# A GPS graph layer with routed experts: bias rows issued by SyncE, owner scatters first, dispatch in four groups

## The chip, the cores and the metric

The kernel runs on one core of a Trainium2 chip. The metric is the device time of one execution in microseconds.

## The reference

The layer takes 625 nodes of 512 numbers and 10,625 edges with three relation types, and has 16 experts. Cut to what matters:

```python
xn = layernorm(x)
xr = einsum('nd,rde->rne', xn, W_rel)                      # 3 relations
agg = segment_sum(xr[edge_type, src] + b_rel[edge_type], dst)
h_self = (xn @ W_self[node_type]) + b_self[node_type]      # 3 node types
gnn = relu(h_self + agg)
mix = linear_attention(xn; Wqkv, temperature) @ Wproj.T + bproj   # 8 heads
x = x + gnn + mix
xf = layernorm(x)
probs = softmax(xf @ switch_w.T + switch_b)
routes = argmax(probs); pos = place of the token within its expert
keep = pos < 46
y = buf[expert, pos] @ expert_w[expert].T + expert_b[expert]
out = x + where(keep, y[routes, pos], xf) * max(probs)
```

Each weight product is held to more than half precision by a high and a low 16-bit part.

## The kernel before, in words

Tokens stand in NT = 5 tiles of T = 125. One list, TASKS (from line 241), fixes the order in which PE, ACT and DVE take their tasks; each of the three engines runs through the same list. SP and POOL have programs of their own. Matrices follow one another in the list MATS (k, v, q, r0, p, r1, r2, s0, s1, s2, e0 to e15) through three stage buffers: SP loads matrix i when matrix i - 3 has been consumed (lines 570 to 591).

Matrices get ready in three ways. A *turn* is four transposes of PE (line 781) into one of three banks (tbank), emptied by ACT (high part, line 1036) and then DVE (low part, line 1161); e6 to e15 go this way. *direct* (r and s matrices) is a conversion by ACT (line 1063) and DVE (line 1314). *nat* (e0 to e5) is a conversion by ACT and DVE (lines 1072, 1325) followed by two DMA transposes that SP issues (turn_expert, lines 558 to 568); SP issues them when it comes to the matrix three further on, and waits for both before it loads that matrix. So e5's load waits for e2's pair, e6's for e3's, e7's for e4's and e8's for e5's.

Edges are sorted by destination and cut into 20 windows. For each window POOL builds one-hot rows of the destination (row_onehots, line 695; three buffers, so window w needs the products of window w - 3 done), DVE builds one-hot codes (line 1301), and PE multiplies them into a count matrix that ACT puts into at_sb (line 1110). Between windows PE runs the relation products (line 793), the self terms (jobs 0 to 6), the attention output (line 907) and the projection (y, line 924). The self terms are computed for tokens sorted by node type; POOL stores them to HBM (line 722) and gathers them back in token order (line 725) behind the last window's one-hots.

The aggregate (line 962) multiplies at_sb with xr, 30 products for each of five tiles. Rows 125 and 126 of at_sb and xr hold the biases of relations and node types: xr row 125 gets each relation's bias five times, row 126 the self bias, and at_sb row 126 the types. Fifteen DMAs write these rows (lines 729 to 737), and the first aggregate waits for all of them (line 954). Behind each aggregate come the second layer norm (dev), its transposes (lx), logits (lo), and turns of e6; then routing in two batches (cum, pos, route), which ends with the slots of the tokens (line 1514).

Dispatch (dp, line 995): PE multiplies tokens (high and low part, four chunks of 128) with slot one-hots, five products a task, here 8 experts x 48 slots = 384 columns. A task is dp(half, part, chunk), 16 in all. ACT empties it (line 1055), for half 0 and the low part DVE (line 1518). The tasks share tbank with the turns. Experts e (ex, line 1013): 8 products, ACT (line 1136) and DVE (line 1534), and after each odd one a scaling by the owner table's second column (line 1542), after which POOL adds the pair's rows to the output by an indirect DMA (line 769). Turns of later experts and the other half's dispatch are woven between. base(t) (lines 1522, 1526) adds to the output what the experts don't: dropped tokens and expert biases; it needs five gathers of bias rows by POOL (line 752, semaphore s_bt) and comes behind experts 0, 1 and 2. The owner table is written by five indirect scatters (line 757) and read back (line 762, s_own).

Of the kernel before, what the change touches and what calls it, by code (L numbers as in the profile page):

```python
# [5 lines left out]
def gps_layer_kernel(  # L6
# [34 lines left out]
    P = 128  # L41
    N, D = x.shape
    NE = src.shape[0]
    R = W_rel.shape[0]
# [6 lines left out]
    T = N // NT  # L51
# [28 lines left out]
    EH = EX // 2  # L80
# [4 lines left out]
    with ctx:  # L85
# [209 lines left out]
        beside = dispatch(1)  # L295
        TASKS += beside[0:1]
        for e in range(EX):
            later = (e + 1) // 2 - 1 + AHEAD
            other = turns(f"e{later}")[(1 - e % 2) * 2:][:2] if 1 <= e and later < EX else []
            other = other + beside[e + 1:e + 2]  # L300
            TASKS += weave(expert(e), other)
            TASKS += [("base", t) for t in range(NT) if t // 2 == e]
# [244 lines left out]
        def _(sp):  # L547
# [22 lines left out]
            for i, m in enumerate(MATS):  # L570
                if i >= NSTAGE:
                    old = MATS[i - NSTAGE]
                    if bydma(old):
                        turn_expert(int(old[1:]))
                        wait_split(sp, old)
                    elif ("turn", old, KC - 1) in tr.first:
                        tr.wait_filled(sp, ("turn", old, KC - 1))
                    else:
                        sp.wait_ge(s_dlo, DIRECT.index(("direct", old, 1)) + 1)
                if m == f"e{EX - 3}":  # L580
# [15 lines left out]
        def _(pool):  # L596
# [117 lines left out]
            for g in range(NW // WGROUP - 2, NW // WGROUP):  # L714
                pool.wait_ge(s_wk[g], 16 * WGROUP)
                for w in range(g * WGROUP, (g + 1) * WGROUP):
                    row_onehots(w)

            mr.wait_emptied(pool, ("self", NT - 1))
            mr.wait_emptied(pool, ("self", JOBS - 1))  # L720
            for a, b in ((0, EVEN), (EVEN, T)):
                pool.dma_start(tiled(sorted_y, a, b), xs[a:b, :, :]).then_inc(s_ysort, 16)
# [5 lines left out]

            pool.wait_ge(s_blo, 1)
            for part, rows in enumerate((brow_hi, brow_lo)):  # L730
                for r in range(R):
                    pool.dma_start(xr[T:T + 1, part, r * NT:(r + 1) * NT, :],  # L732
                                   rows[r:r + 1, :].unsqueeze(1).to_broadcast([1, NT, D])).then_inc(s_brows, 16)
                    pool.dma_start(xr[T + 1:T + 2, part, r * NT, :], rows[R + r:R + r + 1, :]).then_inc(s_brows, 16)
            pool.wait_ge(s_types, 1)
            for r in range(NTY):
                pool.dma_start(at_sb[T + 1:T + 2, r * NT, :], type_of[r:r + 1, :]).then_inc(s_brows, 16)
# [9 lines left out]
            pool.wait_ge(s_init, 16)  # L747
            mr.wait_filled(pool, ("agg", NT - 1))
            nc.gpsimd.memset(bT[96:P, :, :, CS:HALF], 0.0).then_inc(s_const, 1)  # L749
            pool.wait_ge(s_slot, len(BATCHES))  # L750
            for t in range(NT):
                pool.indirect_dma_start(bias_tok[:, t, :], None, expert_b,  # L752
                                        bass.IndirectOffsetOnAxis(ap=slots[:, 1, t:t + 1].bitcast(U32), axis=0),
                                        bounds_check=EX - 1, oob_is_err=False).then_inc(s_bt, 16)

            for t in range(NT):
                pool.indirect_dma_start(owner_dram,  # L757
                                        bass.IndirectOffsetOnAxis(ap=slots[:, 0, t:t + 1].bitcast(U32), axis=0),
                                        token[:, t, :], None, bounds_check=NBT * P - 1, oob_is_err=False)\
                    .then_inc(s_scat, 16)  # L760
            pool.wait_ge(s_scat, 16 * NT)
            pool.dma_start(owner[:], owner_dram.rearrange("(i p) c -> p i c", p=P)).then_inc(s_own, 16)
            pool.wait_ge(s_own, 16)
# [805 lines left out]
```

## Time and profile before

| | us |
|---|---|
| median of three runs | 317.74 |
| lowest, highest | 314.63, 320.73 |
| profiled execution | 317.1 |
| its span | 315.2 |
| PE busy | 266.5 (85%) |
| DVE busy | 215.9 (69%) |
| POOL busy | 160.6 (51%) |
| ACT busy | 122.2 (39%) |
| mean granted clock of TensorE | 0.935 |

All times below are microseconds from the start of the profiled execution's span. What lies around the span is 1.9 us. A timeline row has start, length, engine, line, operation, what is written from what, shapes and count; in brackets stands how long the engine was idle before it, and what ended that. A PE product's length contains its drain, so the spacing of starts is what a product costs. Busy shares say little where several stages have different limits; the idle brackets and the releasers say more.

### The profile page before, as it was taken

To read this page: it belongs to the slowest core of one execution; us is meant where nothing else is said; L and a number is where in the kernel's file an instruction comes from. 1 tells how busy PE (TensorE), PEld (TensorE's weight loads), DVE (VectorE), ACT (ScalarE), POOL (GpSimd) and SP (SyncE) were. 2 spreads that over 40 slices of the span, in tenths; PEclk is the share of its full clock that TensorE was granted. 3 is DMA by queue.
4 is the path that set the end of the run, shared out by engine and by line. 5 is a ranking of instruction groups with operands and counts; after the bars stand their busy time and mean duration, and the time that the engine had idled before them with its cause. 6 is when DMAs were issued, how large, how long until landed. Compare 5 with 4: busy or idle time off the path is not lost.

```text
span 315.2 us, 4384 instructions
## 1 busy us (share of the span) xinstructions
PE 266.5 (85%) x1388; PEld 151.5 (48%) x1388; DVE 215.9 (69%) x519; ACT 122.2 (39%) x202; POOL 160.6 (51%) x214
## 2 busy tenths in 40 slices
PE   0589998999999999999799209999977985999960
PEld 0435556554444455444344104555565554677730
DVE  4745676784998998998754400887878657667860
ACT  1333310534254555644332200442154343566640
POOL 8923590397979998999553940000010850034311
PEclk9979999999999999999899858999975999899995
DMA  6981404159914344074758997399433534198211
GB/s 191 333 165 72 134 11 137 40 170 232 278 26 138 133 132 139 1 137 148 123 195 197 130 256 156 98 124 238 135 133 133 182 117 135 58 304 234 36 19 18
DMA packets 45252, 44.46 MB, mean 141 GB/s; under 512 B 28331, under 2 KB 28489, under 8 KB 45232
## 3 DMA queue, kind: packets, MB, share of 16 engines
q1 hardware_dynamic: 40160, 36.12, 43.2%
q0 software_dynamic: 5072, 8.09, 11.1%
q8 instruction: 11, 0.18, 0.3%
q14 instruction: 9, 0.07, 0.1%
HBM read 33.14 MB, written 5.81 MB: 124 GB/s over the span
## 4 chain that ended last, share of the span: by engine, by line
PE 58%; POOL 20%; issue 6%; DVE 6%; DMA 5%; ACT 1%; POOLq 1%; ACTq 0%
PE mbank L793 25%; PE mbank L962 10%; POOL onehot_l L695 10%; PE tbank L781 8%; PE mbank L1013 7%; PE abank L805 3%; DMA at_sb<-brow 2%; DMA sorted_y_scratch<-xs 2%; PE mbank L879 1%; PE abank L975 1%; POOL owner_scratch L757 1%; POOL xs L725 1%; PE tbank L995 1%; POOL xr L732 1%; POOL xr L752 1%
## 5 line engine op out<-in xcount | busy, mean ns | idle before, releaser
L695 POOL TENSOR_SCALAR onehot_l<-iota_s,wkeys 128x125 f16<-128x125 f16 x85 | 65.5, 788 | 8.9 <-PE abank L805 8.8
L793 PE MATMUL mbank<-whi,xhi 128*128 128x512 f16 (+1 forms) x148 | 56.8, 384 | 0.8 <-POOL tri L654 0.8
L793 PE MATMUL mbank<-whi,xlo 128*128 128x512 f16 (+1 forms) x148 | 56.9, 385 | 0.0
L793 PE MATMUL mbank<-wlo,xhi 128*128 128x512 f16 (+1 forms) x148 | 56.7, 383 | 0.0
L781 PE MATMUL tbank<-ident,stage 128*128 128x128 f32 x224 | 36.9, 298 | 15.2 <-DMA stage<-in_L_mix_Wqkv_dram 10.4
L962 PE MATMUL mbank<-xr,at_sb 126*128 126x512 f16 (+1 forms) x150 | 35.1, 390 | 13.6 <-DMA at_sb<-brow 13.6
L781 PEld LDWEIGHTS tbank<-ident,stage 128*128 128x128 f32 x224 | 30.4, 155 | 23.5 <-issue 16.8
L1301 DVE TENSOR_SCALAR early<-iota_s,wkeys 128x480 f16<-128x480 f16 x100 | 33.2, 395 | 0.2 <-PE abank L805 0.2
L769 POOL DMA_INDIRECT out_dram<-early,owner x8 | 11.8, 1477 | 36.8 <-DVE early L1542 36.2
L962 PEld LDWEIGHTS mbank<-xr,at_sb 126*128 126x128 f16 (+1 forms) x150 | 14.8, 101 | 31.1 <-issue 16.0
L1036 ACT ACTIVATE whi<-tbank 128x512 f16<-128x512 f32 x28 | 16.6, 598 | 21.6 <-PE tbank L781 21.6
L805 PE MATMUL abank<-early,onehot_l 128*128 128x480 f16 x100 | 23.5, 366 | 0.1
L749 POOL MEMSET at_sb<- 32x1024 f16 x1 | 0.9, 946 | 43.7 <-PE mbank L962 43.7
L793 PEld LDWEIGHTS mbank<-whi,xlo 128*128 128x128 f16 (+1 forms) x148 | 14.6, 98 | 17.9 <-issue 0.8
L793 PEld LDWEIGHTS mbank<-whi,xhi 128*128 128x128 f16 (+1 forms) x148 | 14.6, 99 | 16.8 <-POOL tri L654 1.0
L793 PEld LDWEIGHTS mbank<-wlo,xhi 128*128 128x128 f16 (+1 forms) x148 | 14.6, 99 | 16.0 <-issue 0.8
L1161 DVE SCALAR_TENSOR_TENSOR wlo<-tbank,whi 128x512 f16<-128x512 f32 x28 | 18.5, 686 | 3.7 <-ACT whi L1036 3.4
L1534 DVE SCALAR_TENSOR_TENSOR early<-mbank,early 48x512 f32<-48x512 f32 x16 | 10.9, 683 | 12.7 <-ACT early L1136 11.4
L1086 ACT ACTIVATE xr<-mbank 125x512 f16<-125x512 f32 x15 | 9.0, 597 | 23.9 <-PE mbank L793 23.8
L1161 DVE SCALAR_TENSOR_TENSOR xlo<-tbank,xhi 128x500 f16<-128x500 f32 (+1 forms) x18 | 12.0, 676 | 8.7 <-ACT xhi L1039 8.2
L1110 ACT ACTIVATE at_sb<-abank 126x480 f16<-126x480 f32 x20 | 11.4, 568 | 14.5 <-PE abank L805 14.5
L995 PE MATMUL tbank<-early 125*128 125x384 f16 x80 | 15.7, 339 | 1.5 <-issue 0.6
(248 smaller groups left out, 488.1 us busy)
## 6 DMA issues: line engine op xcount, KB each, us to landing
stage<-in_L_ffn_expert_w_dram SPq DMA_DIRECT2D x16, 1024.0 KB, 5.5
stage<-in_L_gnn_W_rel_dram SPq DMA_DIRECT2D x3, 1024.0 KB, 5.6
stage<-in_L_gnn_W_self_dram SPq DMA_DIRECT2D x3, 1024.0 KB, 6.6
stage<-in_L_mix_Wqkv_dram SPq DMA_DIRECT2D x2, 1024.0 KB, 13.4
x_sb<-in_x_dram SPq DMA_DIRECT2D x5, 224.0 KB
xs<-sorted_x_scratch POOLq DMA_DIRECT2D x1, 1120.0 KB, 8.9
sorted_y_scratch<-xs POOLq DMA_DIRECT2D x1, 1120.0 KB, 5.6
out_dram<-x_sb SPq DMA_DIRECT2D x1, 1120.0 KB
```

The lines of the kernel that those rows point to most:

```text
L695: last = nc.gpsimd.tensor_scalar(onehot_l[:, w % NL, j, 0:T], iota_s[:, 0:T], wkeys[:, w, 0, j:j + 1], None, ALU.is_equal)
L769: pool.indirect_dma_start(out, bass.IndirectOffsetOnAxis(ap=owner[0:HALF + CS, i, 0:1].bitcast(U32), axis=0), yexp[0:HALF + CS, i % NY, :] ...
L781: last = nc.tensor.transpose(tr.bank(task)[:, i, 0:n], chunk, ident[0:n, 0:n])
L793: last = nc.tensor.matmul(bank, lhs, rhs[:, kc, :], start=first, stop=(kc == KC - 1 and n == 2))
L805: last = nc.tensor.matmul(window_bank(b), onehot_l[:, l, j, :], onehot_h[:, o, j, :], start=(first and j == 0), stop=(final and j == J - 1 ...
L962: last = nc.tensor.matmul(mr.bank(u)[:], at_sb[0:held, n, t * P:(t + 1) * P], xr[0:held, part, n, :], start=(n == 0 and part == 0), stop=( ...
L995: last = nc.tensor.matmul(slots_in(task), xf[0:T, part, t, kc * P:(kc + 1) * P], slot_of[0:T, t, half * EH * CS:(half + 1) * EH * CS], sta ...
L1013: last = nc.tensor.matmul(mr.bank(u)[0:HALF + CS, :].rearrange("p (f r) -> p f r", r=P), bT[:, i, e, 0:HALF + CS], rows, start=(i == 0 and ...
L1036: ins = nc.scalar.activation(hi_of(task[1])[:, :, i * P:(i + 1) * P], bank[:], ACT.Copy, scale=WS)
L1110: nc.scalar.activation(window_rows(i), window_bank(i % 2)[0:T + 1, :].rearrange("p (s r d) -> p s r d", s=NT, r=R), ACT.Copy).then_inc(s_a ...
L1161: V.scalar_tensor_tensor(out=low, in0=tr.bank(task)[:, :, 0:low.shape[2]], scalar=scale, in1=high, op0=ALU.mult, op1=ALU.subtract).then_in ...
L1301: last = V.tensor_scalar(onehot_h[:, o, j, :], iota_s[:, 0:HW], float(shift), codes[:, j], ALU.add, ALU.is_equal)
```

## The change

Four things. The fifteen bias-row DMAs go from POOL to SP, which issues them just before the load of s2, behind waits for their sources and for everything that used the overwritten rows. POOL stores the self terms before the one-hots of window 18, not behind those of window 19; the gathers stay behind window 19. POOL scatters the owners first, then gathers the expert biases of tiles 0 and 1, reads the owner table, and gathers those of tiles 2 to 4; base comes one expert later. Dispatch has four groups of four experts (192 columns, 32 tasks); two tasks go beside each of experts 0 to 11, and none ahead of expert 0.

```diff
-    EH = EX // 2
+    EH = EX // 4
...
         TASKS += dispatch(0)[0:2] + E8[2:3] + dispatch(0)[2:4] + E8[3:4] + dispatch(0)[4:]
-        beside = dispatch(1)
-        TASKS += beside[0:1]
+        beside = dispatch(1) + dispatch(2) + dispatch(3)
         for e in range(EX):
             later = (e + 1) // 2 - 1 + AHEAD
             other = turns(f"e{later}")[(1 - e % 2) * 2:][:2] if 1 <= e and later < EX else []
-            other = other + beside[e + 1:e + 2]
+            other = other + beside[2 * e:2 * e + 2]
             TASKS += weave(expert(e), other)
-            TASKS += [("base", t) for t in range(NT) if t // 2 == e]
+            TASKS += [("base", t) for t in range(NT) if 1 + t // 2 == e]
...
+                if m == "s2":
+                    sp.wait_ge(s_blo, 1)
+                    for part, rows in enumerate((brow_hi, brow_lo)):
+                        for r in range(R):
+                            sp.dma_start(xr[T:T + 1, part, r * NT:(r + 1) * NT, :],
+                                         rows[r:r + 1, :].unsqueeze(1).to_broadcast([1, NT, D])).then_inc(s_brows, 16)
+                            sp.dma_start(xr[T + 1:T + 2, part, r * NT, :], rows[R + r:R + r + 1, :])\
+                              .then_inc(s_brows, 16)
+                    sp.wait_ge(s_types, 1)
+                    sp.wait_ge(s_bproj, NT)
+                    sp.wait_ge(s_lim, 1)
+                    sp.wait_ge(s_kst, 64)
+                    for r in range(NTY):
+                        sp.dma_start(at_sb[T + 1:T + 2, r * NT, :], type_of[r:r + 1, :]).then_inc(s_brows, 16)
...
                 for w in range(g * WGROUP, (g + 1) * WGROUP):
+                    if w == NW - 2:
+                        mr.wait_emptied(pool, ("self", NT - 1))
+                        mr.wait_emptied(pool, ("self", JOBS - 1))
+                        for a, b in ((0, EVEN), (EVEN, T)):
+                            pool.dma_start(tiled(sorted_y, a, b), xs[a:b, :, :]).then_inc(s_ysort, 16)
                     row_onehots(w)
...
-            mr.wait_emptied(pool, ("self", NT - 1))
-            mr.wait_emptied(pool, ("self", JOBS - 1))
-            for a, b in ((0, EVEN), (EVEN, T)):
-                pool.dma_start(tiled(sorted_y, a, b), xs[a:b, :, :]).then_inc(s_ysort, 16)
             pool.wait_ge(s_ysort, 32)
...
-            pool.wait_ge(s_blo, 1)
-            for part, rows in enumerate((brow_hi, brow_lo)):
...
-                pool.dma_start(at_sb[T + 1:T + 2, r * NT, :], type_of[r:r + 1, :]).then_inc(s_brows, 16)
...
+            def scatter_owners(a, b):
...
+            def gather_biases(a, b):
...
             pool.wait_ge(s_slot, len(BATCHES))
-            for t in range(NT):
-                pool.indirect_dma_start(bias_tok[:, t, :], None, expert_b,
...
-            for t in range(NT):
-                pool.indirect_dma_start(owner_dram,
...
+            scatter_owners(0, NT)
+            gather_biases(0, 2)
             pool.wait_ge(s_scat, 16 * NT)
             pool.dma_start(owner[:], owner_dram.rearrange("(i p) c -> p i c", p=P)).then_inc(s_own, 16)
+            gather_biases(2, NT)
             pool.wait_ge(s_own, 16)
```

The two new functions hold the loops that stood there, over tiles a to b.

## Rows read from the trace of the kernel before

**Rows 1.** Waits of PE from 126 us on: who, whom, total, times, longest
```profile
PE mbank L962 <- DMA at_sb<-brow: 13.6, 1, 13.6
```

**Rows 2.** The chain of waits, 160 to 190 us: start, length, what
```profile
183.12 5.91 DMA at_sb<-brow
```

**Rows 3.** Timeline of PE, 120 to 192 us: start, length
```profile
170.28 5.35 PE L924 MATMUL mbank<-early 128*128 128x512 f16 x24
189.27 3.06 PE L962 MATMUL mbank<-xr,at_sb 127*128 127x512 f16 x7 [13.63 <-DMA at_sb<-brow]
```

**Rows 4.** Timeline of POOL, 140 to 192 us
```profile
159.30 3.03 POOL L695 TENSOR_SCALAR onehot_l<-iota_s,wkeys 128x125 f16<-128x125 f16 x5 [5.30 <-PE abank L805]
162.28 1.57 POOL L722 DMA_DIRECT2D sorted_y_scratch<-xs  x2
169.67 1.12 POOL L725 DMA_INDIRECT xs<-sorted_y_scratch,rank  x1 [5.82 <-DMA sorted_y_scratch<-xs]
...
176.04 0.59 POOL L732 DMA_DIRECT2D xr<-brow_hi  x1
```

**Rows 5.** Timeline of SP from 0 us: the loads of the weights
```profile
0.99 4.19 SPq L550 DMA_DIRECT2D x_sb<-in_x_dram  x10
...
69.04 27.66 SPq L589 DMA_DIRECT2D stage<-in_L_gnn_W_self_dram  x3
```

**Rows 6.** Timeline of DVE, 140 to 192 us
```profile
151.59 0.75 DVE L1337 SCALAR_TENSOR_TENSOR xs<-mbank,jmask,xs 125x512 f32 x1
...
176.35 2.54 DVE L1325 SCALAR_TENSOR_TENSOR stage<-stage,natural_hi 128x1024 f16<-128x1024 f32 x2
```

**Rows 7.** Timeline of SP, 140 to 192 us
```profile
168.03 3.12 SPq L564 DMA_TRANSPOSE whi<-natural_hi  x1
171.21 3.17 SPq L567 DMA_TRANSPOSE wlo<-stage  x1
181.93 0.37 SPq L589 DMA_DIRECT2D stage<-in_L_ffn_expert_w_dram  x1
```

**Rows 8.** Timeline of SP, 190 to 312 us
```profile
193.73 0.37 SPq L589 DMA_DIRECT2D stage<-in_L_ffn_expert_w_dram  x1
...
210.05 0.37 SPq L589 DMA_DIRECT2D stage<-in_L_ffn_expert_w_dram  x1
...
219.96 41.91 SPq L589 DMA_DIRECT2D stage<-in_L_ffn_expert_w_dram  x5
```

**Rows 9.** DMA issues: out<-in, count, KB each, us to landing
```profile
stage<-in_L_ffn_expert_w_dram SPq DMA_DIRECT2D x16, 1024.0 KB, 5.5
...
xr<-in_L_ffn_expert_b_dram,slots POOLq DMA_INDIRECT x5, 3.4
...
wlo<-stage SPq DMA_TRANSPOSE x4, 5.0
```

**Rows 10.** Timeline of PE, 189 to 236 us
```profile
204.06 0.60 PE L781 MATMUL tbank<-ident,stage 128*128 128x128 f32 x4
```

**Rows 11.** Stretches: PE, PEld, DVE, ACT, POOL busy (count), PEclk, DMA share, GB/s
```profile
266.70:271.00 4.30, 4.25 (x17) 2.85 (x18) 3.75 (x6) 1.19 (x2) 0.00 (x0) 0.60 0.00 0
```

**Rows 12.** The chain of waits, 268 to 300 us
```profile
272.04 0.44 PE tbank L781 x4
...
273.77 0.81 PE tbank L995 x5
```

**Rows 13.** Timeline of POOL, 225 to 312 us
```profile
244.22 1.10 POOL L752 DMA_INDIRECT xr<-in_L_ffn_expert_b_dram,slots  x1 [14.34 <-DVE slots L1514]
...
259.84 0.94 POOL L762 DMA_DIRECT2D owner<-owner_scratch  x1 [1.99 <-DMA owner_scratch<-token,slots]
```

**Rows 14.** Timeline of DVE, 230 to 286 us
```profile
257.02 0.75 DVE L1526 SCALAR_TENSOR_TENSOR x_sb<-xr,rt,x_sb 125x512 f32<-125x512 f32 x1
```

**Rows 15.** Timeline of PE, 236 to 286 us
```profile
252.25 0.40 PE L1013 MATMUL mbank<-whi,at_sb 128*112 128x512 f16 x1
...
266.75 0.67 PE L781 MATMUL tbank<-ident,stage 128*128 128x128 f32 x4 [3.17 <-DVE wlo L1161]
```

More of the change, by code:

```diff
@@ L727, in _ @@
                                         bounds_check=N - 1, oob_is_err=False).then_inc(s_yback, 16)
-            pool.wait_ge(s_blo, 1)
-            for part, rows in enumerate((brow_hi, brow_lo)):
[L731 to L736, printed above, removed]
-                pool.dma_start(at_sb[T + 1:T + 2, r * NT, :], type_of[r:r + 1, :]).then_inc(s_brows, 16)
             link(nc.gpsimd.memset(token[:], 0.0))
@@ L747, in _ @@
             pool.wait_ge(s_init, 16)
+            def scatter_owners(a, b):
+                for t in range(a, b):
+                    pool.indirect_dma_start(owner_dram,
+                                            bass.IndirectOffsetOnAxis(ap=slots[:, 0, t:t + 1].bitcast(U32), axis=0),
+                                            token[:, t, :], None, bounds_check=NBT * P - 1, oob_is_err=False)\
+                        .then_inc(s_scat, 16)
+            def gather_biases(a, b):
+                for t in range(a, b):
+                    pool.indirect_dma_start(bias_tok[:, t, :], None, expert_b,
+                                            bass.IndirectOffsetOnAxis(ap=slots[:, 1, t:t + 1].bitcast(U32), axis=0),
+                                            bounds_check=EX - 1, oob_is_err=False).then_inc(s_bt, 16)
             mr.wait_filled(pool, ("agg", NT - 1))
@@ L750, in _ @@
             pool.wait_ge(s_slot, len(BATCHES))
-            for t in range(NT):
-                pool.indirect_dma_start(bias_tok[:, t, :], None, expert_b,
-                                        bass.IndirectOffsetOnAxis(ap=slots[:, 1, t:t + 1].bitcast(U32), axis=0),
-                                        bounds_check=EX - 1, oob_is_err=False).then_inc(s_bt, 16)
-            for t in range(NT):
-                pool.indirect_dma_start(owner_dram,
-                                        bass.IndirectOffsetOnAxis(ap=slots[:, 0, t:t + 1].bitcast(U32), axis=0),
-                                        token[:, t, :], None, bounds_check=NBT * P - 1, oob_is_err=False)\
-                    .then_inc(s_scat, 16)
+            scatter_owners(0, NT)
+            gather_biases(0, 2)
             pool.wait_ge(s_scat, 16 * NT)
             pool.dma_start(owner[:], owner_dram.rearrange("(i p) c -> p i c", p=P)).then_inc(s_own, 16)
+            gather_biases(2, NT)
             pool.wait_ge(s_own, 16)
```

## The prediction

> **What bounds the kernel now.** I read the waits of PE first, since PE is the busiest engine. From 126 us on it has one long wait, 13.6 us, for the DMA that writes at_sb from brow [rows 1]. The chain of waits, read next, shows that DMA as the last of POOL's fifteen bias-row issues: it lands 5.91 us after 183.12 [rows 2]. PE's own timeline shows what stands around it: the products y3 and y4 end near 175.6, nothing runs until 189.27, and the first 7 aggregate products then take 3.06 us [rows 3], 0.43 us each, where a 512-column product has 0.217 (24 in 5.35 us, the last one's drain of 0.17 taken off [rows 3]). So the wait costs 13.6 + 7 x 0.217 = 15.1 us. POOL's timeline tells why the rows are late: one-hots to 162.3, two stores of the self terms, 5.8 us of waiting for them, five gathers of 1.3 us (169.67 to 176.04), and only then the bias rows [rows 4]. SP's timelines come next, since whatever PE wins here it must also have weights for [rows 5, 7, 8]; last POOL, DVE and PE from 240 us on, where routing and the experts follow [rows 12 to 15].
>
> **Bias rows from SyncE.** SP issues the fifteen ahead of the load of s2, the last of the three self loads, whose issue ends at 96.7 (69.04 + 27.66 [rows 5]). Of POOL's semaphores it waits for there (brow, types, bproj, limits, keys stored), all were set before POOL's sorting gathers, so no wait: I take 0. Issue costs 0.42 us on SP (ten in 4.19 [rows 5]), 6.3 us for fifteen. s2's load then goes out near 102.6 and lands 5.5 later [rows 9], 108.1. ACT converts s2 only after two products and windows of r2, at about 115 (seven us of cover). At 1 us an issue, the dearest POOL issue of this kind [rows 4], it would land at 117.2, 2 us late: bounds 0 and +2, taken 0. The rows land near 108, far ahead of the aggregate.
>
> **Self-term store before window 18.** POOL reaches this point near 150 and has to wait for DVE's last self term, 151.59 + 0.75 = 152.3 [rows 6]. Two issues take 1.57 us [rows 4], so window 18's one-hots end 4 us later, at 158; window 19's start is set by PE (5.30 us of idle before it, to 159.30 [rows 4]) and stays. PE consumes window 18 at 165, so the delay is covered by 7 us. The store has landed before POOL is free at 162.3, the five gathers end at 168.9, and DVE needs them only behind the first aggregate. Cost 0.
>
> **The aggregate therefore starts when PE is free**, at 175.6, at full clock: -15.1 us. What is late next is a weight transfer. The first turn of e6 stands in PE's order behind the second aggregate, at 204.06 [rows 10]; it would now come at 189.0. Its load goes out at 193.73 [rows 8], once both transposes of e3 are done, those follow e2's, and each pair is serial on SP. Bounds for e2's pair: its low half went out at 171.21 and was done at 181.93, 10.7 us, among the gathers and the bias rows [rows 7]; a low transpose takes 5.0 in the median [rows 9], which gives 176.2. Now the bias rows are gone and the gathers are issued 7 us earlier, but e4's load and their tail still overlap. The nearest row is e5's pair, which shared the queues with a load: 210.05 to 219.96, 9.9 us from the load and some 9.4 from the high half [rows 8]. So e2 is done at 168.03 + 9.4 = 177.5. e3's pair, again beside a load (e5's), takes 9.9: 187.4 (DVE delivers e3's low half at 178.9 [rows 6], in time for it). e6's load lands 5.5 later, at 192.9: PE stalls 3.9 us, and a stall of this size has been followed by a low granted clock: after 3.17 us of idle it stood at 0.60 in the mean of 4.3 us [rows 11, 15], most of that at 1.2 GHz in place of 2.4, a loss of 0.4 x 4.3 = 1.7. Sum of this stage: -15.1 + 3.9 + 1.7 = **-9.5 us**. With e2 at 176.2 the stall is 2.6; with e2 unchanged at 181.9 it is 199.2 - 189.0 = 10.2. e4's and e5's pairs follow in the same cadence and leave e7 and e8 over 10 us of slack.
>
> The Trainium skill bears on this: "Trainium Kernel Development and Optimization", Key Constraints, says that queues of SP, ACT and POOL run on the same 16 DMA engines and that issuing from several saves only issue time. By that rule, the fifteen transfers would be no cheaper from SP and the gain must come from their place in time alone; the sum above has it so.
>
> **Dispatch in four groups.** 80 products of 384 columns (0.81 us for five [rows 12]) become 160 of 192. By columns a task of five costs 0.41, thirty-two 13.3 against sixteen at 13.0. I take +0.3 in work, and bound it above by a weight load that no longer hides: LDWEIGHTS at 0.10 each would bring 160 x 0.10 = 16, +3; nothing below. But what matters is the filling of PE. The expert phase runs on three transpose banks. Until 246.0 dispatch waits on DVE (route, then the low tokens) in both kernels. From there I walk the ring with short tasks: two products, e8's last turn (DVE frees its bank at 248.6), four more, the last copied at 249.9. e0 starts at 249.9, not 252.25 [rows 15]. But eight short tasks (3.3 us) are behind it, where nine long ones (7.3 us) were. Work left without stalls: before, 16 experts x 1.73 + 28 turns x 0.44 [rows 12] + 7 x 0.81 = 45.7, to 297.9; after, 27.7 + 12.3 + 24 x 0.41 = 49.9, to 299.8. That is **+1.9**.
>
> **Owner scatters first, biases behind, base one expert later.** POOL's ten indirect issues ran from 244.22 until 257.85 (259.84 less the 1.99 of waiting [rows 13]), 1.36 us each. Now: five scatters to 251.0, two bias gathers to 253.7; the scatters have landed by 254, the owner table is read at about 254 and in at 257 (2.8 us; before 262.6). Three more gathers start at 255.0, 256.3 and 257.6; the last lands 3.4 later [rows 9], 261.0, and with POOL as busy as before I take **261.5**. DVE needs all five for the first base, which now stands behind expert 1, where DVE arrives at 258. In front of everything else in DVE's queue, that is a wait of 3 us, then two bases (four operations of 0.75 [rows 14], one done): 263.8. Behind them are e9's low halves, at 264.5. PE, meanwhile, has e0, e1 and three quarters of e2 done at 258.5, and its next dispatch product needs the bank that e9's turn holds: idle **5.7 us**, to 264.2, then 1.7 for the clock, then about 1.1 more when bases 2 and 3 (3 us of DVE) stand ahead of e10's turns, and 0.6 at the end as now. Sum of stalls 9.1. Before: 1.1 and 3.17 [rows 15], 1.7, 0.6: 6.6. Difference **+2.5**. The gain of the earlier owner table is not realised: DVE waited 1.5 us for it before, and now waits for the biases. Bounds: if the biases were in by 259 (2 us after the last issue), PE's stall would be 3.2, no worse than before, +0; if they land 6 us after issue, beside e11's load, +5. The store of the base waits on the last base, which moves by one expert; it goes out after e10's turn anyway, cost 0.
>
> The Trainium skill's "DMA: Bandwidth & Descriptors", Anatomy of one DMA, has for a DMA of POOL about 2.0 us plus bytes over 436 GB/s: an estimate of 2.6 us for a 256 KB gather, where the row has 3.4. By the page the biases would be in 0.8 us sooner and the end would come 0.8 us sooner; I go by the row.
>
> **Sum.** -9.5 + 1.9 + 2.5 = -5.1. The profiled execution took 317.1 us (span 315.2), so **312.0 us**. The median of the runs shown is 317.74, 0.2% above the profiled one, so either may stand as the base. The measurement can tell about 2% from no change, here 6.3 us: faster means under 310.8.
>
> **Rivals.** (1) *The transposes run free.* With POOL's traffic gone e2 is done at 176.2 or before, e3's pair by 185, e6 lands at 190.5: a stall of 1.5 and no lower clock (idles of 1.3 us stand in the trace of PE with little loss). -13.6 + 4.4: **307.9**. For it: 5.0 in the median for a low transpose. Against it: the same gathers still run up to 172. Chance 0.20. (2) *The bias wait is cheap.* Landing near 259, or DVE late by itself: +1.9 in place of +4.4, **309.5**. For it: the first gathers land in 3.2 to 3.4. Against it: three issues of 1.3 stand behind the owner read, and nothing shortens them. Chance 0.18. (3) *The gain is swallowed by e6's weights*, the other side: DMA is the bound between 168 and 200, and the pair of e2 is done only at 181.9 as before. Then e6 lands at 199.2, PE stalls 10.2 + 1.7, and -3.2 + 4.4 gives **318.3**, slower than before. It decides from e2's end at about 180.9 on. For it: e2's low half took twice the usual. Against it: the bias rows and most gathers have left that stretch. Chance 0.12. (4) *s2 comes late* or the aggregate waits for another releaser than the bias rows, so that the change doesn't do what it says: a part of the 13.6 stays, about **315**. For it: SP issues of one-partition rows stand in no row. Chance 0.06. Forecast: 0.44, its own range 309.5 to 315.
>
> **How the numbers follow.** Below 310.8 lie (1), (2) and a seventh of the forecast: 0.45. Above 323.4 lies only an excess of (3), or (3) with the upper bounds of the products: 0.05. The rest, 0.50, is within 2%. The range that holds 8 in 10 runs from 306.0 (between (1) alone and (1) with (2), 305.4) to 318.0 (short of (3)).
>
> **What would show it.** Right: PE's first aggregate near 175.6 with no DMA wait; e6's first turn waiting 3 to 5 us for its stage; e2's pair done at 177 to 178; DVE's longest wait of the last stage on the bias gathers, at 261 to 262; PE idle 5 to 6 us in e2; e0 2 us earlier relative to the routing. Wrong: e6's turn without a wait (1) or with 10 us (3), a base that waits for nothing (2), or a wait for bias rows still ahead of the aggregate (4). The spread of the runs shown is 2%, so a result at 310 or 314 would not speak against the mechanism.

## The result, and the profile after

In the comparison made with the prediction the changed kernel took 321.75 us in the median (319.64 to 322.24) and the kernel before 316.19 (312.95 to 320.73). The ratio is **1.020, with an interval of 1.015 to 1.025**: slower, by some 6 us; whether by as much as 2% is open. Forecast were 312.0 us, faster by 5. All ratios leave out executions that took over 1.5% more than the fastest of their kernel; the profiled execution is such a one in b_groups (326.21 us) and in m_spread_e6late (312.62), so times read from these two profiles are upper bounds.

The profiled execution took 322.16 us (span 320.6; before 315.2). Two landmarks cut it into parts. The first dispatch product stood at 242.37 before; the last eight products of expert 15 began at 303.24. The stage between the two ("the back stage" below) took 60.9 us.

The timeline of PE in the kernel after (start, length, engine, line, operation, tiles, shape, count, and in brackets the idle time ahead and who ended it):

```profile
169.57 5.35 PE L936 MATMUL mbank<-early 128*128 128x512 f16 x24
174.76 11.84 PE L974 MATMUL mbank<-xr,at_sb 127*128 127x512 f16 x54
186.44 0.59 PE L793 MATMUL tbank<-ident,xs 125*128 125x125 f32 x4
186.87 1.46 PE L974 MATMUL mbank<-xr,at_sb 126*128 126x512 f16 x6
195.61 1.12 PE L793 MATMUL tbank<-ident,stage 128*128 128x128 f32 x4 [7.28 <-DMA stage<-in_L_ffn_expert_w_dram]
...
235.91 0.96 PE L1007 MATMUL tbank<-early 125*128 125x192 f16 x5 [0.63 <-issue]
237.87 0.96 PE L1007 MATMUL tbank<-early 125*128 125x192 f16 x5 [1.00 <-DVE xr L1173]
...
243.78 0.98 PE L1007 MATMUL tbank<-early 125*128 125x192 f16 x10 [0.68 <-DVE xr L1173]
245.26 0.40 PE L1025 MATMUL mbank<-whi,at_sb 128*112 128x512 f16 x1 [0.50 <-ACT at_sb L1067]
...
253.65 0.38 PE L1025 MATMUL mbank<-wlo,at_sb 128*112 128x512 f16 x1
262.82 0.96 PE L1007 MATMUL tbank<-early 125*128 125x192 f16 x5 [8.79 <-DVE wlo L1173]
...
269.68 0.57 PE L1007 MATMUL tbank<-early 125*128 125x192 f16 x5 [1.71 <-DVE wlo L1173]
...
274.81 0.57 PE L1007 MATMUL tbank<-early 125*128 125x192 f16 x5 [1.33 <-DVE wlo L1173]
```

The first change did its work: where PE idled 13.63 us for a bias row [rows 3], the aggregate now follows the products y at once. Part of that is given back by e6's weights, 7.28 us. The first dispatch product comes at 235.91, 6.5 us sooner. Then the back stage loses all of it: e0 starts 9.35 us behind that product, where it was 9.88 (252.25 [rows 15]), and in the middle of expert 2 stands a hole of 8.79 us where the longest was 3.17 [rows 15]. The last eight products begin at 309.21: the back stage took 73.3 us, 12.4 more. -6.5 and +12.4 make +5.9; the span grew by 5.4.

Behind the two long holes PE is slow too. This is the view of stretches (us; busy us and count of PE, PEld, DVE, ACT and POOL; granted clock; DMA share; GB/s):

```profile
188.00:200.00 12.00, 4.72 (x19) 3.17 (x18) 7.04 (x15) 3.30 (x7) 0.00 (x0) 0.62 0.94 180
...
236.00:245.00 9.00, 7.09 (x48) 5.64 (x47) 5.85 (x16) 2.41 (x6) 5.72 (x6) 0.66 0.11 4
...
262.00:270.00 8.00, 5.48 (x30) 4.01 (x31) 5.84 (x10) 2.34 (x5) 0.00 (x0) 0.75 0.00 0
270.00:309.00 39.00, 37.02 (x262) 26.75 (x259) 25.64 (x42) 24.68 (x51) 9.23 (x7) 1.00 0.48 131
```

After the hole at 254 to 263 the granted clock is 0.75 in the mean of 8 us: five dispatch products take 0.96 us, where they take 0.57 behind the holes of 1.71 and 1.33 us. It is 0.66 in the whole stretch ahead of e0.

What PE waits for in expert 2 is DVE, and DVE stands in front of a DMA. The timeline of DVE in the kernel after:

```profile
252.89 0.48 DVE L1554 TENSOR_SCALAR early<-early,owner 112x512 f32<-112x512 f32 x1
253.30 0.74 DVE L1534 SCALAR_TENSOR_TENSOR x_sb<-xs,rt,x_sb 125x512 f32<-125x512 f32 x1
259.87 0.75 DVE L1538 SCALAR_TENSOR_TENSOR x_sb<-xr,rt,x_sb 125x512 f32<-125x512 f32 x1 [5.83 <-DMA xr<-in_L_ffn_expert_b_dram,slots]
...
261.99 1.28 DVE L1173 SCALAR_TENSOR_TENSOR wlo<-tbank,whi 128x512 f16<-128x512 f32 x2
```

The owner table is there in time (252.89, no wait). The next step of DVE, the first base, is blocked 5.83 us on the bias gathers, and e9's low halves (261.99), which free PE's bank, are queued behind it. POOL's timeline shows when those gathers went out:

```profile
237.76 1.05 POOL L755 DMA_INDIRECT owner_scratch<-token,slots  x1 [13.57 <-DVE slots L1526]
...
243.24 0.97 POOL L755 DMA_INDIRECT owner_scratch<-token,slots  x1 [0.31 <-issue]
244.51 1.06 POOL L763 DMA_INDIRECT xr<-in_L_ffn_expert_b_dram,slots  x1 [0.30 <-issue]
245.88 1.02 POOL L763 DMA_INDIRECT xr<-in_L_ffn_expert_b_dram,slots  x1 [0.31 <-issue]
249.51 0.94 POOL L773 DMA_DIRECT2D owner<-owner_scratch  x1 [2.62 <-DMA owner_scratch<-token,slots]
...
253.40 1.51 POOL L763 DMA_INDIRECT xr<-in_L_ffn_expert_b_dram,slots  x1 [0.30 <-issue]
```

And SP's timeline, which loads run beside them, with the transposes of e2 (167.31, 171.49) and e3 (179.14, 184.53) that decide over e6's load at 188.97:

```profile
97.65 0.84 SPq L583 DMA_DIRECT2D xr<-brow_hi  x1
98.53 0.56 SPq L585 DMA_DIRECT2D xr<-brow_hi  x1
...
107.44 0.59 SPq L602 DMA_DIRECT2D stage<-in_L_gnn_W_self_dram  x1
...
167.31 4.13 SPq L563 DMA_TRANSPOSE whi<-natural_hi  x1
171.49 3.29 SPq L566 DMA_TRANSPOSE wlo<-stage  x1
178.68 0.37 SPq L602 DMA_DIRECT2D stage<-in_L_ffn_expert_w_dram  x1
179.14 5.33 SPq L563 DMA_TRANSPOSE whi<-natural_hi  x1
184.53 2.07 SPq L566 DMA_TRANSPOSE wlo<-stage  x1
188.97 0.37 SPq L602 DMA_DIRECT2D stage<-in_L_ffn_expert_w_dram  x1
...
242.31 0.37 SPq L602 DMA_DIRECT2D stage<-in_L_ffn_expert_w_dram  x1
252.77 0.37 SPq L602 DMA_DIRECT2D stage<-in_L_ffn_expert_w_dram  x1
```

The loads of e11 (242.31) and e12 (252.77) fall on the last scatter (243.24) and on the last gather (253.40). The DMA view, asked for the scatter, the first and the last of the late gathers one at a time, has the time from issue to landing as its last column:

```profile
owner_scratch<-token,slots POOLq DMA_INDIRECT x1, 6.0
xr<-in_L_ffn_expert_b_dram,slots POOLq DMA_INDIRECT x1, 3.2
...
xr<-in_L_ffn_expert_b_dram,slots POOLq DMA_INDIRECT x1, 6.4
```

6.0 for the scatter and 6.4 for the gather beside a load, 3.2 for the gather of 250.75 without one. (The two early gathers, beside e11's load, took 5.3 and 5.5, the one of 252.10 4.6.) The trace of before held the same fact: its e11 load went out at 248.30, and its five gathers have a median of 3.4 [rows 9], but the fifth, issued at 249.78, asked for alone, shows

```profile
xr<-in_L_ffn_expert_b_dram,slots POOLq DMA_INDIRECT x1, 5.7
```

### The profile page after: what moved, and what is told of

Same layout as the page of the kernel before. It is cut to its first block, busy times and chain, and to the rows that moved or that the text cites. A ratio compares the mean times of both kernels' runs of the same rounds, so it can differ in the third digit from the quotient of the medians.

```text
span 320.6 us, 4581 instructions
## 1 busy us (share of the span) xinstructions
PE 268.6 (84%) x1468; PEld 155.6 (49%) x1468; DVE 216.7 (68%) x519; ACT 124.2 (39%) x218; POOL 153.0 (48%) x199
## 4 chain that ended last, share of the span: by engine, by line
PE 61%; DVE 16%; POOL 7%; DMA 5%; issue 5%; ACT 2%; SPq 1%; POOLq 1%; DVEq 0%; ACTq 0%
PE mbank L805 25%; PE mbank L974 8%; PE tbank L793 7%; PE mbank L1025 6%; PE abank L817 4%; PE mbank L936 4%; DVE early L1313 3%; PE tbank L1007 3%; DMA stage<-in_L_ffn_expert_w_dram 2%; DMA xr<-in_L_ffn_expert_b_dram,slots 2%; PE mbank L891 1%; DMA wlo<-stage 1%; DVE x_sb L1538 1%; POOL owner_scratch L755 1%; DVE stage L1337 1%
## 5 line engine op out<-in xcount | busy, mean ns | idle before, releaser
L708 POOL TENSOR_SCALAR onehot_l<-iota_s,wkeys 128x125 f16<-128x125 f16 x85 | 63.6, 765 | 3.6 <-PE abank L817 3.4
L793 PE MATMUL tbank<-ident,stage 128*128 128x128 f32 x224 | 35.0, 297 | 18.3 <-DMA stage<-in_L_mix_Wqkv_dram 10.3
L793 PEld LDWEIGHTS tbank<-ident,stage 128*128 128x128 f32 x224 | 29.7, 155 | 24.6 <-issue 12.1
L1313 DVE TENSOR_SCALAR early<-iota_s,wkeys 128x480 f16<-128x480 f16 x100 | 34.1, 405 | 0.0
L1007 PE MATMUL tbank<-early 125*128 125x192 f16 x160 | 19.9, 264 | 14.3 <-DVE wlo L1173 11.8
L1007 PEld LDWEIGHTS tbank<-early 125*128 125x128 f16 x160 | 14.4, 104 | 22.3 <-issue 19.1
L974 PEld LDWEIGHTS mbank<-xr,at_sb 126*128 126x128 f16 (+1 forms) x150 | 15.1, 102 | 17.3 <-issue 2.1
L1048 ACT ACTIVATE whi<-tbank 128x512 f16<-128x512 f32 x28 | 15.8, 596 | 15.2 <-PE tbank L793 15.2
L1067 ACT ACTIVATE at_sb<-tbank 128x192 f16<-128x192 f32 x28 | 9.2, 330 | 26.8 <-PE tbank L1007 25.9
```

Source lines behind the costliest of these rows:

```text
L708: last = nc.gpsimd.tensor_scalar(onehot_l[:, w % NL, j, 0:T], iota_s[:, 0:T], wkeys[:, w, 0, j:j + 1], None, ALU.is_equal)
L793: last = nc.tensor.transpose(tr.bank(task)[:, i, 0:n], chunk, ident[0:n, 0:n])
L974: last = nc.tensor.matmul(mr.bank(u)[:], at_sb[0:held, n, t * P:(t + 1) * P], xr[0:held, part, n, :], start=(n == 0 and part == 0), stop=( ...
L1007: last = nc.tensor.matmul(slots_in(task), xf[0:T, part, t, kc * P:(kc + 1) * P], slot_of[0:T, t, half * EH * CS:(half + 1) * EH * CS], sta ...
L1048: ins = nc.scalar.activation(hi_of(task[1])[:, :, i * P:(i + 1) * P], bank[:], ACT.Copy, scale=WS)
L1313: last = V.tensor_scalar(onehot_h[:, o, j, :], iota_s[:, 0:HW], float(shift), codes[:, j], ALU.add, ALU.is_equal)
```

## The experiments

Ratios are to the kernel before on the same chip, with their intervals; its medians were 314.45, 314.55, 315.3 and 314.75 us in the four groups of runs. Three theories stood at the start. *The wait*: DVE's wait for the biases, with the lower clock behind it, is what costs most. *The products*: the four dispatch groups cost time by themselves. *The weights*: e6's weights take back the gain of the first stage.

### One part alone

**a_front**: the kernel before with the bias rows on SP and the store of the self terms ahead of window 18, nothing else.

```diff
+                if m == "s2":
+                    sp.wait_ge(s_blo, 1)
...
+                    if w == NW - 2:
+                        mr.wait_emptied(pool, ("self", NT - 1))
```

> Only the first stage of the change: bias rows from SyncE and the early store of the self terms; routing, owners, dispatch as before. Theory A (the loss is behind the routing, in the wait for the bias gathers): this part alone keeps its gain. The slots were ready 6.5 us earlier in the changed kernel (POOL's first indirect at 237.76, before 244.22), so the time is 6 to 7 us under before, ratio near 0.98, with e6's first turn waiting 7 us for its load. Rival B (dispatch in four groups is what costs): the same for this run. Rival C (the stage gains nothing that lasts, since the later weights are late too): within 1 us of before.

Measured: 307.26 us, **0.974** [0.966, 0.982]. e6's first turn waited 4.0 us (prediction 3.9), and the first dispatch product came at 232.17. The back stage took 60.6 us, as before: a gain at its start is a gain at the end.

**b_groups**: the kernel before with the four groups alone.

```diff
-    EH = EX // 2
+    EH = EX // 4
...
-        TASKS += beside[0:1]
+        beside = dispatch(1) + dispatch(2) + dispatch(3)
...
-            other = other + beside[e + 1:e + 2]
+            other = other + beside[2 * e:2 * e + 2]
```

> Only dispatch in four groups of four experts, base and owners as before. Theory A: 1.9 us slower than before (up to 3), from the dispatch stage whose short tasks leave PE idle between bank releases, and from no stall longer than before's 3.2 us. Rival B: 6 us slower or more, with PE waiting for DVE's low halves for over 8 us in all.

Measured: 323.06 us, **1.020** [1.011, 1.030]. e0 came 9.35 us behind the first dispatch product, as in the kernel after, and the back stage took 69.1 us, 8.2 more than before. PE stalled 4.4, 0.9 and 1.0 us for DVE's low halves. The 8.2 is too high for the groups alone: the profiled execution is 3.2 us over the median, and DVE waited 2.0 us for the biases in it.

**c_owner**: the kernel before with owners first and each base one expert later.

```diff
+            scatter_owners(0, NT)
+            gather_biases(0, 2)
             pool.wait_ge(s_scat, 16 * NT)
...
+            gather_biases(2, NT)
...
-            TASKS += [("base", t) for t in range(NT) if t // 2 == e]
+            TASKS += [("base", t) for t in range(NT) if 1 + t // 2 == e]
```

> Only the order of POOL's indirects (owners first) and base one expert later; dispatch in two halves. Theory A: the bias gathers are in by 262 at the earliest (1.36 us for each of ten indirects from 244.2, the owner read and the scatter landing between), DVE waits for them behind expert 1, PE stalls 5 to 9 us: 3 to 8 us slower than before. Rival B: within 1 us of before, since the owner table comes earlier and no dispatch task is shorter.

Measured: 319.07 us, **1.011** [1.006, 1.017]. DVE waited 5.1 us for the biases, PE 6.9 us behind it. The back stage took 64.9 us, 4.0 more than before.

So two of the three parts lose by themselves. Multiplied, the three ratios make 1.005, and the kernel after has 1.020: some 1.5% is not in the parts taken singly.

### Is it the wait?

**d_hold**: the kernel after, with SP holding e11's load until the scatters are in and e12's until the biases are.

```diff
+                if m == "e11":
+                    sp.wait_ge(s_scat, 16 * NT)
+                if m == "e12":
+                    sp.wait_ge(s_bt, 16 * NT)
```

> The changed kernel, but SyncE waits for the owner scatters before it loads e11 and for the bias gathers before it loads e12, so that neither load runs beside them. Theory A with contention: the scatters land 3 us after issue (6.0 in the changed kernel), the biases 3.4 after issue (6.4), so they are in near 255 to 256 (259.8), PE's stall of 8.8 us falls to 4 to 5, and the time is 4 us under the changed kernel, ratio to before near 1.007. If the landing is slow for another reason (the gathers behind one another on their own queue), the landing stays at 6 us and the time with it, within 1 us of the changed kernel. Rival B: no change either.

Measured: 315.91 us, **1.004** [1.000, 1.009], 1.5% under the kernel after by the ratios. The five scatters now landed without a wait of POOL, and its last gather went out at 247.65. The DMA view of this kernel from 234 to 249 us has the scatters quick, while the gathers, beside the held e11 load, are still slow (the expectation had 3.4):

```profile
owner_scratch<-token,slots POOLq DMA_INDIRECT x5, 2.2
xr<-in_L_ffn_expert_b_dram,slots POOLq DMA_INDIRECT x5, 4.7
```

DVE's timeline in this kernel reads:

```profile
250.45 0.49 DVE L1558 TENSOR_SCALAR early<-early,owner 112x512 f32<-112x512 f32 x1 [0.81 <-DMA owner<-owner_scratch]
...
252.43 0.75 DVE L1542 SCALAR_TENSOR_TENSOR x_sb<-xr,rt,x_sb 125x512 f32<-125x512 f32 x1 [0.83 <-DMA xr<-in_L_ffn_expert_b_dram,slots]
```

The wait of 5.83 us is 0.83, the hole in PE 4.51 instead of 8.79, and the back stage 68.3 us, 5 less. The collision with two weight loads is shown as the cause of that much. The rest of the 12.4 us stays when the wait is gone: at 68.3 us the back stage is within 1 us of that of the kernel with four groups and the owners and bases as before (67.35, p_front_groups below).

**e_halves**: the kernel after with two groups of eight (the diff of b_groups reversed).

> The changed kernel with dispatch in two halves again; owners first and base one expert later stay. Theory A (one late wait, for the bias gathers, which groups and the later base each make dearer): the first stage's -2.6% and owner order's +1.1% as measured, ratio 0.985, some 5 us above the first stage alone, with one long PE stall for DVE's low halves (5 to 7 us). Rival B (short tasks are the cost as such): the same, since it takes away the short tasks; the two part in the next run.

Measured: 312.51 us, **0.995** [0.991, 0.998], against an expectation of 0.985. The biases still made DVE wait 5.05 us and PE 6.84; the back stage took 66.1 us. But e6's first turn waited 7.0 us in this kernel, 4.0 in a_front, with the same instructions up to there. e0 came 11.44 us behind the first dispatch product, 2.1 more than in the kernel after.

### Can the bases stand elsewhere?

**f_base3**: the kernel after with the bases behind experts 3, 4 and 5, so that the biases are in before DVE asks.

```diff
-            TASKS += [("base", t) for t in range(NT) if 1 + t // 2 == e]
+            TASKS += [("base", t) for t in range(NT) if 3 + t // 2 == e]
```

> The changed kernel with the bases behind experts 3, 4 and 5 in place of 1, 2 and 3; groups of four stay. Theory A: the biases have landed before DVE wants them, PE's stall of 8.8 us, the low clock behind it and the two of 1.7 and 1.3 us go, so the time falls by 10 to 12 us, ratio 0.98 to 0.985; what stays over the first stage alone (0.974) is the 1.9 us of dispatch. Rival B: the groups cost 6 us by themselves, the ratio stays at 0.995 or above.

Measured: 324.49 us, **1.032** [1.024, 1.041]. A miss: slower than the kernel after. DVE did not wait for the biases at all. The stall moved down the chain. DVE's timeline in this kernel:

```profile
274.37 0.75 DVE L1538 SCALAR_TENSOR_TENSOR x_sb<-xr,rt,x_sb 125x512 f32<-125x512 f32 x1
...
290.43 0.68 DVE L1546 SCALAR_TENSOR_TENSOR early<-mbank,early 48x512 f32<-48x512 f32 x1 [6.99 <-DMA out_dram<-early,owner]
```

The last base is done at 275.1, the output store goes out at 275.20, POOL's first addition has to follow the store (282.65), and DVE at expert 8 needs the buffer that this addition reads: 6.99 us, with 4.10 us for PE behind it and 0.96 for e13's weights, which SP loads only behind the store. So the base is held from both sides, by the biases below and by the buffers of the experts' results above.

**g_halves_base3**: the same place of the bases, with two groups.

> The changed kernel with dispatch in halves and the bases behind experts 3, 4 and 5; owners first. Theory A: also before's own stall for the bases and the owner table (1.1 + 3.2 us, and 1.7 for the clock) goes, so it is 4 to 6 us under the first stage alone: ratio 0.955 to 0.962. If groups are worth their 1.9 us, it is 2 us under the same kernel with groups. Rival B: 6 us under it.

Measured: 315.21 us, **1.002** [0.998, 1.006], expected 0.955 to 0.962. The same wait of DVE for the first addition, 9.2 us, and PE waited 4.4 for e13's weights.

**k_spread**: a_front with one base behind each of the experts 0 to 4, to part them without moving the first.

```diff
-            TASKS += [("base", t) for t in range(NT) if t // 2 == e]
+            TASKS += [("base", t) for t in range(NT) if t == e]
```

> The first stage alone, dispatch in halves, biases first as before, and one base behind each of experts 0 to 4 in place of two, two and one. Theory A (what costs PE time among the first experts is DVE busy or waiting ahead of e9's low halves): DVE is away for 1.5 us at a time and not for 3, PE's two stalls (1.3 and 2.8 us in the first stage alone) and the low clock behind them shrink, 2 to 4 us under the first stage alone, ratio 0.960 to 0.968. Rival: the owner table, needed behind expert 1, sets the stall, and the ratio stays at 0.974.

Measured: 312.66 us, **0.995** [0.991, 1.000], expected 0.960 to 0.968. PE's stalls among the first experts shrank to 0.98 and 0.30 us (a_front: 1.33 and 2.79), but the last base came at 266.4, the store at 267.19 (262.90 in a_front), and DVE waited 5.5 us for the first addition, PE 2.2 behind it and 1.3 for e13's weights. Back stage 63.4 us.

### The weights of e6

**h_front_e6late**: a_front with e6's turns one position later in PE's order.

```diff
-        beside_turns = {0: 0, 1: 1, 2: 1, 3: 1, 4: 1}
+        beside_turns = {0: 0, 1: 0, 2: 1, 3: 1, 4: 2}
```

> The first stage alone with the four turns of e6 one tile later in the list (behind aggregates 2, 3 and twice 4 in place of 1 to 4), so that its load has 8 us more. Theory A: PE's wait of 4 to 7 us for e6's stage goes, and with it 1.7 to 2.8 us of low clock: 5 to 8 us under the first stage alone, ratio 0.95 to 0.96. If e6's wait hid another one (e5's transposes, e7's load, the second layer norm), less than half of it comes back.

Measured: 305.61 us, **0.973** [0.965, 0.981], expected 0.95 to 0.96. The wait of 4.0 us for e6's weights is gone, and PE waits 3.4 us for ACT ahead of the logits instead; POOL's first indirect DMA went out at 233.63, in a_front at 234.02. What the weights no longer cost, the logits do.

**m_spread_e6late**: k_spread with the same.

> The same with e6's turns one tile later. Alone that gained nothing that could be told (0.973 against 0.974): PE's wait for e6's stage went and waits of the second layer norm came (3.4 us for ACT ahead of the logits). The same here: within 1 us of the run with spread bases. Rival (the two stages are independent and e6's stall was small in that profile only by chance): 3 us under it.

Measured: 309.76 us, **0.975** [0.969, 0.982], 2% under k_spread where less than 1 us was expected. Its profile, of an execution 2.9 us over the median, shows a wait for the owner table of 6.1 us and a hole in PE of 6.4, and none for the first addition. What makes it faster than k_spread was not found out.

### The groups beside a faster first stage

**n_spread_groups**: k_spread with four groups.

> The run with spread bases, with dispatch in four groups of four: the groups with no late biases and no block of two bases. Theory A, mended by the earlier runs: each expert from 0 to 11 carries two short dispatch tasks that stood ahead of expert 0 or beside nothing before, 4.2 us of PE work, and expert 0 starts only 0.5 us sooner, since the stage ahead of it is paced by bank releases; with 1 us of bank waits beside the experts that is 4 to 6 us over the run with spread bases. Rival (the groups cost only by meeting the bias wait): within 2 us of it.

Measured: 315.79 us, **1.002** [0.998, 1.006], 0.7% over k_spread; expected 4 to 6 us, found 2 to 3. Back stage 67.7 us, 4.3 more than k_spread. DVE waited 1.8 us for the first addition, where k_spread has 5.5. So the cost of the groups is no fixed sum: it is 0.7% here and, by the ratios, 2.0% alone, 2.5% over e_halves and 3.0% with late bases (f_base3 over g_halves_base3).

**p_front_groups**: a_front with four groups, that is, the kernel after with owners and bases as before.

> The first stage and dispatch in four groups together; biases first and bases as before. With the groups' cost alone (1.020) and the first stage (0.974) the product is 0.994. Theory A (groups and late biases each add to one and the same PE stall, so that they are dearer together): this run stays at 0.990 to 0.998, and the owner order adds 2 to 3% on top of it (the changed kernel has 1.020), twice what it adds to halves or to before (0.011 to 0.020). Rival (the first stage and the groups are what clash, for the stage's earlier slots meet the same loads): 1.005 or more.

Measured: 316.82 us, **1.010** [1.007, 1.014]: the rival's number, 3.7% over a_front. The kernel after is 1.0% above it by the ratios, where theory A wanted 2 to 3. The waits of PE in this kernel (who, whom, total, times, longest):

```profile
PE tbank L785 <- DMA stage<-in_L_ffn_expert_w_dram: 8.1, 1, 8.1
PE tbank L999 <- DVE wlo L1165: 5.8, 3, 2.6
```

With a wait for biases of 0.2 us only, the groups take the gain away: the back stage has 67.35 us, 6.75 more than a_front, and the first dispatch product stands at 235.45, 3.3 us behind a_front's 232.17, with e6 waiting 8.1 us. The second part lies ahead of every instruction that the groups change, so the rival's reason, that stage and groups clash, is not shown by it.

**o_front_hold**: h_front_e6late with e11's load held until the scatters are in.

> A version meant to be the fastest: the first stage alone, e6's turns one tile later, and SyncE holding e11's load back until the owner scatters have landed, so that neither biases nor scatters share the DMA engines with it. If the load beside them is what makes them late (as holding it showed in the changed kernel), the owner table is in 1.5 us sooner and PE's stall behind expert 1 (3.0 us) loses as much: ratio 0.965 to 0.970. If the stall is set by the bases in DVE's queue, or if what is won is given back in the wait for the output's store and the first additions, the ratio stays at 0.973.

Measured: 309.09 us, **0.987** [0.984, 0.991], expected 0.965 to 0.970. In the order of the kernel before the scatters are the last of the ten, so e11's load went out at 247.32 and the read of the owner table at 247.46, beside it. DVE waited 4.3 us for the table, and PE 6.0 us behind it where h_front_e6late has 3.0. The hold that helped in d_hold here moved the collision onto the DMA that mattered: the read took 5.9 us, in a_front 2.8. The five bias gathers, with no load beside them, landed in 3.3, 3.5, 3.5, 3.6 and 3.7 us, where a_front, with its load among them, has 6.2 and 7.6 for the last two. So it is the load that makes them late, not their place in POOL's queue.

## Why the prediction was wrong

Two steps of the sum failed, both behind the first dispatch product: the cost of the four groups, and the time at which the biases are in. The back stages show how the parts add up (from the first dispatch product to e0, and from there to the last eight products, by the timelines of PE):

| kernel | groups | owners, bases | to e0, us | behind it, us | back stage, us |
|---|---|---|---|---|---|
| before | 2 | before | 9.88 | 51.0 | 60.9 |
| a_front | 2 | before | 10.14 | 50.45 | 60.6 |
| b_groups | 4 | before | 9.35 | 59.8 | 69.1 |
| p_front_groups | 4 | before | 9.35 | 58.0 | 67.35 |
| c_owner | 2 | after | 9.88 | 55.0 | 64.9 |
| e_halves | 2 | after | 11.44 | 54.6 | 66.1 |
| after | 4 | after | 9.35 | 63.95 | 73.3 |
| d_hold | 4 | after | 9.34 | 58.9 | 68.3 |

The groups cost 6.75 us (p_front_groups less a_front), 7.2 (after less e_halves) or, as an upper bound, 8.2 (b_groups less before), 8.5 with late bases (f_base3 less g_halves_base3) and 4.3 with spread ones. Owners and bases cost 4.0 to 6.0, by the ratios 1.0 to 2.1%. Predicted were 1.9, at most 3, and 2.5, at most 5. Each kernel has one profile, and executions of one kernel differ by 2 us and more, so no figure here is good to a microsecond.

**Bias rows from SyncE, and the store ahead of window 18: right.** The cost of 0 held: SP's fifteen issues took 9.8 us (97.65 to 107.44), not 6.3, and no engine waited for s2. The aggregate started at 174.8 with no wait (predicted 175.6).

**"e2 is done at 177.5 ... PE stalls 3.9 us": the mechanism was right, the size differs by kernel.** e5's load went out at 178.68 and e6's at 188.97, 1.2 and 1.6 us behind the forecast, the load landed in 6.6 us where 5.5 was taken, and PE was there 0.7 us sooner (188.3), so it waited 7.28. In the nine kernels with this front and e6's turns where they were, the wait was 3.9, 4.0, 4.8, 4.9, 5.2, 7.0, 7.3, 7.6 and 8.1 us. The term was -9.5; it measured -6.5 in the kernel after and, in a_front, -10.2 in the profile and -8 by the ratio.

The Trainium skill, "Trainium Kernel Development and Optimization", Key Constraints, has the DMA queues of SP, ACT and POOL on the same 16 DMA engines. The trace agrees: POOL's gather took 6.4 us beside a load that SP had issued, 3.2 without.

**"e0 starts at 249.9, not 252.25 ... Work left without stalls ... That is +1.9": failed.** By this step e0 comes 7.5 us behind the first dispatch product, and the stretch behind e0 gets 4.2 us longer (24 short tasks, 9.8 us, in place of seven long ones, 5.7). In every kernel with four groups e0 came 9.35 us behind that product: 0.5 us sooner than in the kernel before, 0.8 sooner than in a_front, 2.1 sooner than in e_halves. The walk took banks free in time and PE at full clock. The rows after show PE waiting for DVE (1.00 and 0.68 us) and for ACT (0.50), and at a granted clock of 0.66 the five short products take 0.96 us, not 0.41; which of the two holds the stage, no run parts. In the kernel before the clock was 0.93 there:

```profile
242.00:252.00 10.00, 8.80 (x52) 5.21 (x53) 7.22 (x19) 3.48 (x7) 6.25 (x6) 0.93 0.48 158
```

Behind e0 the groups cost 7.55 us where a wait for biases plays no part (p_front_groups less a_front), not 4.2. Its three longer stalls are 5.8 us together, where a_front's two are 4.1: 1.7 more. The last 1.7 us I put down to the clock and to short waits of 0.2 to 0.3 us by the second task of an expert; that share is argued, not shown. The upper bound of +3 priced weight loads that no longer hide, which did not come, and neither stalls nor clock.

**"With POOL as busy as before I take 261.5": failed.** By that step the biases would be in 17.3 us behind POOL's first indirect DMA (261.5 less 244.22 [rows 13]). In the kernel after that DMA went out at 237.76 and DVE had the biases at 259.87, 22.1 us later. The missing 4.8 us are two collisions: the last scatter landed 6.0 us after issue, and held POOL 2.62 us; the last gather took 6.4, where the median row of 3.4 was used. The upper bound that I wrote down ("6 us after issue, beside e11's load, +5") was the case that came, on e12's load. With it PE's hole was 8.79 for 5.7, and the term +4.0 to +6.0 for +2.5, at the top beyond the bound. d_hold shows it: with POOL's wait gone and the last gather in after 4.7 us, the back stage is 5.0 us shorter.

**The rivals.** The one on the other side, the gain swallowed by e6's weights, had the right direction, and a time of 318.3 that is 3.4 us short, by luck: it had the groups and the biases at the same 4.4 us that failed. Its mechanism was a part only: e2's pair ended at 178.7, short of its deciding point of 180.9, and e6 waited 7.3 us, not 10.2. That the transposes run free, or the bias wait is cheap, was not so; no part of the 13.6 us stayed. What I had no rival for is a loss in the groups beyond the bound of +3.

**What stays open.** The ratios of the single parts multiply to 1.005, the kernel after has 1.020. In the profiles most of that lies in the front: a_front reaches the first dispatch product at 232.17, e_halves at 234.94, p_front_groups at 235.45 and the kernel after at 235.91, all with the same instructions up to there, and d_hold, too, reaches it at 232.76. It goes with e6's wait, and so with the transposes of e2 and e3 (e5's load at 175.92 in a_front, 177.34 in p_front_groups, 178.68 after), and with POOL's sorting gathers beside them, whose median landing is 3.7 and 3.5 us in a_front and d_hold and 5.4 to 5.7 in the other three. Why they take longer in some of these kernels, and whether in each of their executions, is not settled; no edit goes with it. The three kernels with the old front differ as much (c_owner 240.09, before 242.37, b_groups 243.40). Nor were two pairs parted that were only run together: bias rows from SP and the early store, owners first and the later bases.

**The best version** is the first stage alone: a_front at 0.974 and h_front_e6late at 0.973, not to be told apart, some 2.6% under the kernel before and 4.5% under the kernel after.

## What to carry to other kernels

Work of PE that is moved out of a stage with waits in it and into one that PE bounds can cost more than it brings: here 0.5 to 2.1 us came back and 6.4 to 10.5 were paid. Ask of each shortened stage what paces it before a gain is booked. A wait on an in-order engine should stand where its input has landed with a bulk load beside it, and a median over five DMAs hides the ones that had the load: ask for the last one by itself. Before a task is put later to dodge a wait, follow who waits for it: here store, additions and the experts' buffers gave a wait of 5.5 to 9.2 us for one of 5.8.

## What the runs showed of the hardware

- A bias gather landed 3.2 to 3.7 us after issue without a load beside it, and 4.3 to 7.6 beside a 1 MB load of SP. The last scatter took 6.0 us in the kernel after and 2.1 in d_hold, where the load was held back; the 8 KB read of the owner table took 2.8 alone and 6.7 beside e11's load in d_hold. The Trainium skill, "DMA: Bandwidth & Descriptors", Anatomy of one DMA, gives a fixed part and a part by bytes, by which 256 KB come to an estimate of 2.6 us; the trace shows 3.2 alone, and twice that in company.
- SP's issues of one-partition rows took 0.51 to 0.59 us, and 0.68 to 0.84 where the row is repeated five times; that of a 1 MB load of an expert takes 0.37.
- Products of 192 columns run at 0.083 us each at full clock (five in 0.41), in step with their columns: the weight loads of 0.10 us did not show.
